# Second expert product: column halves by tokens instead of by hidden chunks

### What does this kernel compute?

```python
x = x + _L0_conv_ref(_gn(x), ...)
t = _to_tokens(x)
t = t + _L1_attn_ref(_ln_t(t), ...)
t = t + _L1_ffn_ref(_ln_t(t), ...)
...
def _L1_ffn_ref(x, router_w, w1, w2, w3):        # E = 8 experts, C = 64, H = 682
    flat = x.reshape(-1, C)
    probs = jax.nn.softmax(flat @ router_w.T, axis=-1)
    topk_probs, topk_idx = jax.lax.top_k(probs, 2)
    topk_probs = topk_probs / (jnp.sum(topk_probs, axis=-1, keepdims=True) + 1e-09)
    gates = jnp.einsum('nk,nke->ne', topk_probs, jax.nn.one_hot(topk_idx, 8))
    h1 = jnp.einsum('nc,ehc->neh', flat, w1)
    h3 = jnp.einsum('nc,ehc->neh', flat, w3)
    h = jax.nn.silu(h1) * h3
    y = jnp.einsum('neh,ech->nec', h, w2)        # the second product
    return jnp.einsum('ne,nec->nc', gates, y)
```

### What was edited?

Each column half now takes all 6 chunks, for half of the tokens: blocks 0 and 2 of the four blocks of tokens go to partitions 0 to 63, blocks 1 and 3 to 64 to 127. So each chunk makes two matmuls with the same weights and half the columns, and no partial sums are left. The copy from PSUM and the turning out cover half the columns, and the gate is multiplied straight from PSUM without the sum of the halves. The semaphore of that sum is replaced by the one of the gated result.

```diff
                 def turn_in(k, buf, quarter):
                     eng.wait_ge(x_in[buf], 32 * (quarter + 1))
-                    wait(eng, both_n, k - 2)
+                    wait(eng, oc_n, k - 2)
...
                 def product(k, par):
                     eng.wait_ge(w2_n, k + 1)
                     wait(eng, yc_n, k)
-                    for pair in range(PAIRS_OF_CHUNKS):
-                        eng.wait_ge(h_n, HCHUNKS * k + 2 * pair + 2)
+                    for c in range(HCHUNKS):
+                        eng.wait_ge(h_n, HCHUNKS * k + c + 1)
+                        blocks = h[par][:, c, 0:width(k)].rearrange("p (j i d) -> p i j d", i=2, d=depth(k))
                         for i in range(2):
-                            c = 2 * pair + i
-                            last = eng.matmul(ps_y[halves(i), 0:width(k)], w2[par][:, c, :], h[par][:, c, 0:width(k)],
-                                              start=(pair == 0), stop=(pair == PAIRS_OF_CHUNKS - 1))
+                            last = eng.matmul(ps_y[halves(i), 0:width(k) // 2].rearrange("p (j d) -> p j d", j=2), w2[par][:, c, :], blocks[:, i],
+                                              start=(c == 0), stop=(c == HCHUNKS - 1))
                     last.then_inc(y_n, 1)
 
                 def turn_out(k):
                     eng.wait_ge(yc_n, k + 1)
                     eng.wait_ge(ext_n, k + 3 if sym(k) else min(k + 3, FTILES))
-                    wait(eng, both_n, k)
-                    for r in range(R):
+                    wait(eng, oc_n, k)
+                    for r in range(R // 2):
                         last = eng.transpose(ps_t[0:depth(k), r * P:(r + 1) * P], y[:, r * depth(k):(r + 1) * depth(k)], s.ident[:, :])
...
-                    eng.activation(y[:, 0:width(k)], ps_y[:, 0:width(k)], ACT.Copy).then_inc(yc_n, 1)
+                    eng.activation(y[:, 0:width(k) // 2], ps_y[:, 0:width(k) // 2], ACT.Copy).then_inc(yc_n, 1)
...
                 def result(k, ring):
                     eng.wait_ge(eo_n, k + 1)
-                    wait(eng, oc_n, k)
-                    eng.tensor_reduce(both[0:depth(k), :, :], ps_t[0:depth(k), :].rearrange("p (r i c) -> p r c i", i=2, c=C), AX.X, ALU.add).then_inc(both_n, 1)
-                    eng.wait_ge(both_n, k + 1)
-                    eng.tensor_tensor(out[ring][0:depth(k), :, :], both[0:depth(k), :, :],
+                    eng.tensor_tensor(out[ring][0:depth(k), :, :], ps_t[0:depth(k), 0:R * C].rearrange("p (r c) -> p r c", c=C),
                                       ex_gate[ring][0:depth(k), :].unsqueeze(2).to_broadcast([depth(k), R, C]), ALU.mult).then_inc(oc_n, 1)
```

More of the change, by code:

```diff
@@ L991 @@
 HPAD = HCHUNK * HCHUNKS
-PAIRS_OF_CHUNKS = HCHUNKS // 2
 SLOT = 512
@@ L1066, in dispatch_and_experts @@
         w2 = [tmp(f"ex_w2_{i}", [HCHUNK, HCHUNKS, C]) for i in range(2)]
-        both = tmp("ex_both_halves", [P, R, C])
         out = [tmp(f"ex_out{i}", [P, R, C]) for i in range(OUTS)]
@@ L1086, in dispatch_and_experts @@
         x_in = [sem(f"ex_x_in{i}") for i in range(4)]
-        gate_n, turned_n, ext_n, w13_n, w2_n, h1_n, h3_n, act_n, h_n, y_n, yc_n, eo_n, both_n, oc_n = (
-            sem(f"ex_{n}") for n in ("gate", "x", "xt", "w13", "w2", "h1", "h3", "act", "h", "y", "y_copied", "o", "o_halves", "o_copied"))
+        gate_n, turned_n, ext_n, w13_n, w2_n, h1_n, h3_n, act_n, h_n, y_n, yc_n, eo_n, oc_n = (
+            sem(f"ex_{n}") for n in ("gate", "x", "xt", "w13", "w2", "h1", "h3", "act", "h", "y", "y_copied", "o", "o_copied"))
         added = [sem(f"ex_added{i}") for i in range(OUTS)]
```

### Where does the old version spend its time?

The page is one execution under the profiler, slowest core; times in us unless marked ns, Lnnn a source line. Parts: engine busy times, 40 slices in busy tenths (PEclk is TensorE's granted clock), DMA queues, the critical chain, the costliest instruction groups (busy, mean ns, idle before and its releaser), DMA issues.

```text
span 1043.3 us, 24041 instructions
## 1 busy us (share of the span) xinstructions
PE 873.5 (84%) x8576; PEld 526.1 (50%) x8576; DVE 605.7 (58%) x1386; ACT 475.3 (46%) x933; POOL 410.6 (39%) x524
## 2 busy tenths in 40 slices
PE   4683999999997899799887887877679999999840
PEld 4353687777776566477766322222223333333430
DVE  1360688777884667457975555654335655565534
ACT  1131566666665334345542444433235555555420
POOL 0000455555554101004456546665644344434560
PEclk9865999999999799999997789888889999999965
DMA  6226100000000990000002102111111111111108
GB/s 182 60 72 119 28 9 8 10 10 10 8 8 28 341 305 3 2 2 17 19 20 63 31 14 54 43 40 41 38 33 44 43 36 46 44 44 37 35 3 241
DMA packets 103437, 57.22 MB, mean 55 GB/s; under 512 B 68261, under 2 KB 97793, under 8 KB 103360
## 3 DMA queue, kind: packets, MB, share of 16 engines
q1 hardware_dynamic: 89920, 46.61, 17.2%
q0 software_dynamic: 9088, 8.55, 2.5%
q10 hardware_dynamic: 4352, 1.05, 0.5%
HBM read 26.02 MB, written 28.97 MB: 53 GB/s over the span
## 4 chain that ended last, share of the span: by engine, by line
PE 38%; DVE 8%; issue 5%; another core or an unknown queue 3%; ACT 1%; DMA 1%; POOL 0%; DVEq 0%; ACTq 0%; SPq 0%; POOLq 0%
PE bank L1350 18%; PE bank L1360 9%; PE bank L1283 2%; PE bank L1369 2%; PE bank L1336 2%; PE bank L1274 2%; DVE norm_T L1755 1%; PE bank L1256 1%; PE bank L1265 1%; PE bank L1292 1%; ACT norm_T L1465 1%; DMA norm_T<-chosen_out 1%; DVE av_og L1510 1%; PE bank L1310 0%
## 5 line engine op out<-in xcount | busy, mean ns | idle before, releaser
L1350 PE MATMUL bank<-ex_xt,ex_w 64*114 64x512 f32 (+7 forms) x936 | 224.2, 601 | 50.9 <-DVE norm_T L1755 37.3
L1755 DVE TENSOR_TENSOR norm_T<-norm_T,bank 114x512 f32<-114x512 f32 (+7 forms) x234 | 143.9, 637 | 201.0 <-ACT norm_T L1465 123.2
L1234 POOL DMA_INDIRECT chosen_out<-ex_out,ex_id x156 | 155.2, 995 | 196.2 <-DVE ex_out L1707 146.7
L1465 ACT ACTIVATE norm_T<-bank 114x512 f32<-114x512 f32 (+7 forms) x234 | 127.9, 558 | 139.3 <-PE bank L1350 86.9
L1226 POOL DMA_INDIRECT slot_x<-rows,slots x128 | 123.2, 962 | 106.9 <-issue 64.0
L1350 PEld LDWEIGHTS bank<-ex_xt,ex_w 64*114 64x114 f32 x936 | 78.7, 182 | 143.6 <-issue 104.0
L1360 PE MATMUL bank<-norm_T,ex_w 114*64 114x512 f32 (+7 forms) x468 | 110.7, 613 | 1.5 <-ACT ex_w L1452 1.5
L462 POOL TENSOR_TENSOR probs<-shifted,win_rden 128x512 f32<-128x512 f32 x64 | 66.7, 1043 | 104.5 <-DVE win_rden L656 97.9
L1360 PEld LDWEIGHTS bank<-norm_T,ex_w 114*64 114x64 f32 x468 | 32.8, 152 | 79.2 <-issue 65.9
L642 DVE TENSOR_REDUCE win_max<-ps_s 128x8 f32<-128x512 f32 x64 | 43.9, 686 | 36.8 <-PE ps_s L502 36.8
L1458 ACT ACTIVATE norm_T<-bank 128x512 f32<-128x512 f32 (+7 forms) x39 | 21.8, 559 | 82.7 <-PE bank L1360 54.6
(11 more groups left out here) (261 smaller groups left out, 1493.7 us busy)
## 6 DMA issues: line engine op xcount, KB each, us to landing
slot_x<-blank SPq DMA_DIRECT2D x1, 17028.0 KB, 56.4
ex_x<-slot_x SPq DMA_DIRECT2D x39, 132.0 KB
ex_x<-slot_x SPq DMA_DIRECT2D x39, 128.0 KB
norm_T<-chosen_out SPq DMA_DIRECT2D x8, 512.0 KB, 6.9
w_in<-in_L_ffn_w_dram SPq DMA_DIRECT2D x24, 168.0 KB
chosen_out<-ex_out,ex_id POOLq DMA_INDIRECT x156
wlocal_in<-in_L_conv_w_local_dram SPq DMA_DIRECT2D x2, 1152.0 KB, 7.3
norm_T<-in_x_dram SPq DMA_DIRECT2D x4, 512.0 KB, 8.9
```

Source lines behind the costliest of these rows:

```text
L1234: eng.indirect_dma_start(s.chosen_out[:, :], bass.IndirectOffsetOnAxis(ex_id[k % OUTS][:, j:j + 1].bitcast(U32), 0), out[k % OUTS][:, j, : ...
L1350: eng.matmul(ps[b][0:HCHUNK, 0:width(k)], w13[par][halves(i), c * HCHUNK:(c + 1) * HCHUNK], xt[par][halves(i), 0:width(k)], start=True, st ...
L1465: eng.activation(act[c % DEEP][:, 0:width(k)], ps_1[c % DEEP][0:HCHUNK, 0:width(k)], ACT.Silu).then_inc(act_n, 1)
L1755: eng.tensor_tensor(h[par][:, c, 0:width(k)], act[c % DEEP][:, 0:width(k)], ps_3[c % deep3(k)][0:HCHUNK, 0:width(k)], ALU.mult).then_inc(h ...
```

### How fast was the old version?

| | |
|---|---|
| median of 3 runs | 1053.41 us |
| the profiled execution's own time | 1045.11 us |
| its span in the profile | 1043.3 us |
| TensorE (PE) busy | 873.5 us (84%), 8576 instructions |
| its weight loads (PEld) busy | 526.1 us (50%), 8576 instructions |
| VectorE (DVE) busy | 605.7 us (58%), 1386 instructions |
| ScalarE (ACT) busy | 475.3 us (46%), 933 instructions |
| GpSimd (POOL) busy | 410.6 us (39%), 524 instructions |
| second product on PE, line 1360 | 110.7 us, 468 records |

### What did the forecast say?

TensorE was taken as the bound in the steady tiles only; 4 us there (less at most 1 us for the product), 1.5 us early and 0.5 us in shrinking tiles were summed to minus 6 us: 1047.5 us, range 1042.5 to 1052.0.

### What happened to the run time?

Run time went up by 2.2%.

The kernel became slower: 1071.26 us against 1046.33 us, medians of 10 runs each, a ratio of 1.0225 (95% interval 1.0179 to 1.0270).

What follows compares the result with a forecast made beforehand.

Steps and rivals of the forecast that it cites:

- The length of the product on TensorE: Steady tiles: 24 half-length instructions for 12, same columns streamed; 2.73 us before, 2.73 to 2.78 us forecast.
- a product of 256 columns in a small tile: Profile before: 1.51 against 2.79 us; read as keeping the slope, so weight loads stay hidden.
- Turning out two blocks instead of four: TensorE, each tile: two blocks fewer are 256 columns, saving 0.21 us at 0.11 us per 128 columns.
- The step that failed: Steady tiles: TensorE is the bound without idle time; VectorE and ScalarE have slack, so their savings do not count.
- The steady tiles as a whole (13 to 31): Some 19 saturated tiles give 4 us, less at most 1 us for the product.
- The shrinking tiles at the end: Last tiles: products too short to hide their loads, but the reduction leaves the chain; about minus 0.5 us together.
- The way to slower that I named: Short matmuls expose loads: product 0.4 us longer over 39 tiles, against 0.21 us saved each, gives 1057 us; slower 0.07.
- my sum of 6 us: Whole kernel: the savings of steady, early and shrinking tiles together, minus 6 us, so 1047.5 us.
- the up to 1 us that I allowed for the product: Some 19 saturated tiles: at most 1 us lost to a longer product, 0.05 us allowed per product.
- Dropping the reduction: Early tiles: the 0.68 us reduction stands on the chain; counted as 1.5 us, as later waits may swallow the gain.

### Why was the prediction wrong?

I forecast 1047.5 us from a median of 1053.41 us, faster by 6 us; the kernel became 2.25% slower (1.0179 to 1.0270). The main cause is that the second product is cut into twice as many matmuls of half the length: with that alone done to the kernel before, it took 1058.06 us against 1033.81 us, ratio 1.0249 (1.0156 to 1.0343), as much as the whole change. In the steady tiles the profile shows how it harms: while GpSimd scatters results, ScalarE is released late behind the short matmuls; its copy of the product starts 0.87 us behind TensorE's next group (the middle of 19 tiles) in place of 0.12 us.

- **The length of the product on TensorE** was right. I took 2.73 to 2.78 us, and it takes 2.74 us. The weight loads stayed hidden, as a product of 256 columns in a small tile had suggested. (The 24 and 12 that I counted as instructions are records; the program has 12 matmuls in place of 6.)
- **Turning out two blocks instead of four** was right in size: 0.21 us foreseen, 0.22 us measured (0.59 to 0.37 us). It reaches the tile time only where ScalarE's delay is hidden: the tiles written out at the end take 9.26 us at best, against 9.46 us.
- **The step that failed**: that TensorE alone sets the steady tiles, so that slack on ScalarE and VectorE leaves only the columns to be counted. It took for granted that ScalarE is released as promptly behind 12 short matmuls as behind 6 long ones. Before, ScalarE's copy of the product starts 0.12 us after TensorE's next group; after, 0.7 to 1.5 us in most tiles and 0.87 us in the middle, and the copy of the turned rows and sometimes a silu come late with it. TensorE's turning out and next hidden chunks wait for those. Ten looped tiles went from 94.7 to 99.6 us at a granted clock of 1.00 in both. The steady tiles as a whole (13 to 31) were to give 3 to 4 us and cost 6.5 us (170.2 to 176.7 us).
- **The shrinking tiles at the end**, from tile 31 to 38, were to give 0.5 us and went from 52.3 to 56.6 us. I expected weight loads to be exposed there; a product of 192 tokens kept its length when cut (1.14 us against 1.13 us, with plain transfers in place of the scatter). What the runs show in its place is late releases and a lower granted clock (0.92 to 0.86), not told apart: with 8 matmuls in the product, in place of 6, these tiles took 56.4 us although the copy was on time.
- **The way to slower that I named**, exposed weight loads that lengthen the product by 0.4 us per tile, had the right side and the wrong mechanism: the product's own time hardly moved. Its price was added up wrongly too: 0.4 us less the 0.21 us saved, over 39 tiles, is 7.4 us, so about 1061 us and not 1057 us. And my sum of 6 us took off nothing of the up to 1 us that I allowed for the product.
- **Dropping the reduction** was to give 1.5 us in the early tiles. With the reduction alone left out the time was 0.9975 of before (0.9929 to 1.0021), which holds 1.5 us and zero alike. ScalarE's copy stayed at 0.12 us, although the scatter started 0.7 us earlier in the tile, so an earlier scatter is not what does the harm. In the changed kernel the early tiles (0 to 13) took 10.9 us more in the profiled pair.
- **What the delay needs**: with the short matmuls kept and the scatter by row numbers replaced by plain transfers, ScalarE's copy starts at 0.12 us again and a steady tile takes 9.48 us. With the scatter kept and 8 matmuls in the product, in place of 6, steady tiles were untouched; with 10 the copy came 0.67 us behind the next group in the looped tiles, and on time in tiles 27 to 31.

Why the trace of before misleads here: TensorE's row shows starts, and modelled ends. In the Trainium skill, "Perfetto Trace Analysis", section "Tensor Engine Instruction (MATMUL, LD_WEIGHTS)", the reported end is estimated from the instruction's size, and the semaphore update follows only after PSUM has acknowledged the writes. The traces agree in this much: the product's group looks equally long with 12 and 24 records (2.73 and 2.74 us), while the engine that waits for it starts 0.12 us, or 0.7 us and more, behind the start of the next group. One sign stood in the trace of before all the same: in a shrinking tile ScalarE's silu began 2.62 us after its hidden matmuls had started, and TensorE idled 2.06 us for it; with plain transfers the silu began after 0.83 us.

Still open: whether the results land late in PSUM or the release itself travels late, and what the scatter does to it. ScalarE itself is not slow: the product's semaphore rises only 0.02 to 0.10 us ahead of its start. The cut doubles the weight loads along with the matmuls (468 to 936 records over the kernel), and the two were not tried apart. The plain transfers also took GpSimd less time (2.13 us for four, against 0.98 us for each with gaps of 0.30 us), and its instructions and its traffic were not tried apart. That short matmuls are harmless without the scatter is shown for the steady tiles alone (9.48 us against 9.47 us), as long matmuls with plain transfers were not run. Nor is it settled how much of the early tiles' loss is this delay: the profiles of two kernels with equal times, the one before and the one without the reduction, differ by 11.6 us there (190.5 and 178.9 us). So of the 17 us between the two profiles the delay is shown to cost 4.9 us, in the ten looped tiles.

### What carries over to other kernels?

Before halving the length of matmuls at equal columns, look at who waits for the last of them and how soon it starts now; a group on TensorE that keeps its length can still release its reader 0.6 us later and more. Where GpSimd scatters by row numbers beside it, count this as a risk of its own, and measure the cut alone. A whole chain of small savings (half a copy, half the turning, no reduction) was worth 0.2 us per tile here, less than the 0.5 us that late releases cost a looped tile.

### What did the runs show of the hardware that was not expected?

- A dense stretch of short matmuls and the scatter by row numbers on GpSimd together delay the start of ScalarE behind TensorE by 0.6 us and more; either alone does not in the steady tiles (0.12 us with 12 records and the scatter, 0.12 us with 24 records and plain transfers).
- In the looped tiles it came in a step: 16 records in 2.73 us were harmless there, 20 in 2.74 us were not. But the same 20 records were harmless again in tiles 27 to 31, from the tile on in which one scatter transfer took 1.28 us in place of 1.01 us.
- It is not tied to this product: in a shrinking tile of the kernel before, a silu began 2.62 us after the start of the hidden matmuls that it waits for, and 0.83 us after it with plain transfers.
- With plain transfers in place of the scatter the kernel took 984.89 us against 1038.02 us, even with the short matmuls, and tiles 0 to 13 fell from 190.5 to 148.7 us.
